# Cross-attention and a routed FFN: context laid out in full on the host, late destinations in two goes, skip weights first, routing spread over units, products turned last

**Profile.** How to read it: one execution, slowest core, us unless ns; L and a number is a source line. 1 busy time by engine, 2 the same in 40 slices (tenths; PEclk the granted TensorE clock), 3 DMA queues, 4 the chain that set the end, 5 groups by cost and what they waited for, 6 DMA issues and landing times. The chain is left out here.

```text
span 433.2 us, 9299 instructions
## 1 busy us (share of the span) xinstructions
PE 403.0 (93%) x2165; PEld 297.3 (69%) x2166; DVE 233.8 (54%) x612; ACT 182.7 (42%) x543; POOL 197.1 (45%) x245
## 2 busy tenths in 40 slices
PE   6699999989989999999889999999999999986993
PEld 6677887868868546556657777777777777754662
DVE  2456758997997386567333433433434334329272
ACT  4424756654454542110034444444444444452552
POOL 2225324328588567757003433434334334335674
PEclk9899999999999999999999999999999999996998
DMA  7987778669998989555323444443444444770758
GB/s 217 260 208 183 169 194 193 159 172 235 283 260 261 341 290 320 193 191 186 88 67 118 118 123 135 120 138 117 118 141 117 130 130 128 250 238 36 244 186 299
DMA packets 45914, 79.69 MB, mean 184 GB/s; under 512 B 6144, under 2 KB 35168, under 8 KB 43840
## 3 DMA queue, kind: packets, MB, share of 16 engines
q1 hardware_dynamic: 39024, 59.57, 50.7%
q0 software_dynamic: 6864, 19.80, 11.9%
HBM read 54.95 MB, written 24.40 MB: 183 GB/s over the span
## 5 line engine op out<-in xcount | busy, mean ns | idle before, releaser
L658 POOL DMA_INDIRECT y_scratch<-toep,dest_i x64 | 61.7, 964 | 115.1 <-ACT toep L483 109.6
L1199 PE MATMUL heads<-w,toep 128*128 x316 | 109.7, 469 | 1.8 <-ACT toep L471 1.1
L1109 PE MATMUL heads<-toep,kv 128*128 128x256 f32 x256 | 78.5, 389 | 6.4 <-DVE kv L689 6.4
L1256 PE MATMUL bank<-w,toep 88*128 x316 | 82.3, 383 | 0.2 <-DVE toep L958 0.2
L1199 PEld LDWEIGHTS heads<-w,toep 128*128 128x128 f32 x316 | 56.4, 190 | 29.8 <-issue 7.8
L602 POOL DMA_INDIRECT rows_scratch<-rows,slot_i x64 | 63.1, 986 | 21.6 <-issue 20.2
L958 DVE COPY toep<-heads 88x256 f32<-88x256 f32 x64 | 26.9, 421 | 62.1 <-PE heads L1209 55.3
L1256 PEld LDWEIGHTS bank<-w,toep 88*128 88x128 f32 x316 | 54.2, 192 | 5.2 <-issue 0.5
L1111 PEld LDWEIGHTS heads<-toep,kv 128*128 128x128 f32 x256 | 48.9, 191 | 6.7
L477 ACT ACTIVATE toep<-heads 128x176 f32<-128x176 f32 x79 | 25.1, 318 | 66.8 <-PE heads L1199 66.8
L703 DVE TENSOR_TENSOR prod<-heads,ctx_rep 128x1024 f32<-128x1024 f32 x32 | 39.1, 1221 | 25.7 <-PE bank L1123 15.5
(11 more groups left out here) (187 smaller groups left out, 502.0 us busy)
## 6 DMA issues: line engine op xcount, KB each, us to landing
ctx_rep<-ctxr_in SPq DMA_DIRECT2D x16, 1024.0 KB, 7.4
toep<-rows_scratch SPq DMA_DIRECT2D x65, 144.0 KB, 2.1
w<-w_in SPq DMA_DIRECT2D x16, 352.0 KB
w<-w_in SPq DMA_DIRECT2D x16, 176.0 KB
rows_scratch<-pad_row SPq DMA_DIRECT2D x17, 144.0 KB
ctx_tr<-ctxt_in SPq DMA_DIRECT2D x16, 128.0 KB, 8.2
toep<-toep_in SPq DMA_DIRECT2D x4, 512.0 KB, 9.2
ctx_n<-ctx_in SPq DMA_DIRECT2D x16, 128.0 KB, 5.9
```

The costliest lines, as they stand in the source:

```text
L658: pool.indirect_dma_start(y_d, bass.IndirectOffsetOnAxis(ap=dest.bitcast(U32), axis=0), y_sb[b], None).then_inc(y_sent[b], 16)
L1109: nc.tensor.matmul(y_ps[par][:, i, :], kv[:, q, 0, h * P:(h + 1) * P], toep[:, q * HH + h, :], start=True, stop=False)
L1199: last = nc.tensor.matmul(up_ps[p], x_tr[p][:, blk, :], w13[:, bass.ds(e, 1), blk, :].rearrange("p a n -> p (a n)"), start=blk == 0, stop= ...
L1256: last = nc.tensor.matmul(dn_ps[p], hid_tr[p][:, c, :], w2[:, bass.ds(e, 1), c, :].rearrange("p a n -> p (a n)"), start=c == 0, stop=c == 1)
```

**Timings so far.**

| what | value |
|---|---|
| median of 3 executions | 437.75 us (435.45 to 437.85) |
| profiled execution, its own time | 434.92 us |
| its span in the profile | 433.2 us |
| busy: TensorE, VectorE, GpSimd, ScalarE | 403.0, 233.8, 197.1, 182.7 us |
| TensorE busy, first 12 us | 7.58 of 12 us |
| TensorE busy, 12 to 30 us | 14.44 of 18 us |
| TensorE busy, 60 to 140 us (units with routing) | 75.51 of 80 us |
| TensorE busy, 225 to 378 us (tiles in the ring) | 153.0 of 153 us |
| TensorE busy, 378 to 400 us (entry into the last tiles) | 15.93 of 22 us |
| TensorE busy, 420 us to the end | 6.14 of 13.2 us |

**Reference program.**

```python
def xattn(v, k, bias, x1, x2, num_heads):        # x1 = x2 = ctx, D = 128, L = 256, 16 heads of 8 channels
    kv = vr[:, :, :, None, :] * x2r[:, :, None, :, :]
    y = irfft(rfft(kv, n=2 * L) * rfft(k, n=2 * L)[None, :, None, None, :], n=2 * L)[..., :L]
    y = y + kv * skip
    return einsum('bhijl,bhil->bhjl', y, x1r).reshape(B, D, L)

def moe(x):                                       # 2048 tokens of 256
    scores = softmax(xt @ Wg.T)                   # 16 experts in 4 groups
    # keep the best 2 groups, then the best 4 experts; combine = their scores
    h = silu(einsum('td,eid->eti', xt, W1)) * einsum('td,eid->eti', xt, W3)
    y = einsum('etd,te->td', einsum('eti,edi->etd', h, W2), combine)
    z = silu(xt @ Ws1.T) * (xt @ Ws3.T) @ Ws2.T
    return y + z

x = x + xattn(layernorm(x), k, fside, ctx, ctx, 8)
x = x + moe(layernorm(x))
```

**Patch.** The host writes the replicated context out (each of its 16 rows 8 times), and its load reads 128 rows in place of a broadcast. The bias is loaded second, and the skip weights are made before the first `kv_blocks` in place of after the first product. The `places` of a batch of routing move to the next unit, `choices` to the third stage, `marks` becomes one reduction; the scatter waits for `placed`, and ScalarE's exponentials come last in their unit. In the steps of the routed tiles TensorE turns the product of tile t-1 behind the down projection of tile t-2, VectorE multiplies before it copies, and ScalarE stores before it copies. The destinations of the last 15 tiles are converted in two goes, four and eleven, and a send waits for its own go.

```diff
+SOON = 4
             def load_rep(u):
                 if u >= 2:
                     sp.wait_ge(prod_ready, (u - 1) * 2)
-                src = ctxr_d[u].unsqueeze(1).to_broadcast([2 * C, C, HH * L])
-                sp.dma_start(ctx_rep[:, u % 2, :, :].rearrange("p h l -> p (h l)"), src).then_inc(cr_in[u % 2], 16)
+                sp.dma_start(ctx_rep[:, u % 2, :, :].rearrange("p h l -> p (h l)"), ctxr_d[u]).then_inc(cr_in[u % 2], 16)
             load_x(0, 2, x_in[0])
+            sp.dma_start(bias_c[:], bias_d).then_inc(bias_in, 16)
             load_tr(0)
             load_toep(0)
             load_n(0)
             load_rep(0)
-            sp.dma_start(bias_c[:], bias_d).then_inc(bias_in, 16)
...
-                if u >= ROUTE0 and (u - ROUTE0) % TB == 0:
-                    exponentials((u - ROUTE0) // TB)
                 if u >= 2:
                     copy_xn(u - 2)
                 if u >= 1:
@@
                     shift1(u + 2)
                     norm1(u + 2)
+                if u >= ROUTE0 and (u - ROUTE0) % TB == 0:
+                    exponentials((u - ROUTE0) // TB)
...
                 copy_up(t, p)
+                store_y(t - 2, p, (t - 2) % DEPTH, (t - 2) // DEPTH)
                 if t > RINGED:
                     copy_h(t - 1, 1 - p)
-                store_y(t - 2, p, (t - 2) % DEPTH, (t - 2) // DEPTH)
...
             def scatter(u, choices):
                 pool.wait_ge(slots_ready, u // TB + 1)
+                pool.wait_ge(placed, u // TB + 1)
...
                 if is_last(t):
-                    pool.wait_ge(last_dest, 1)
+                    pool.wait_ge(last_dest, 1 if t < RINGED + SOON else 2)
...
+            dve.wait_ge(bias_in, 16)
+            dve.wait_ge(const, C_BLOCKS)
+            for i in range(2):
+                nc.vector.tensor_scalar(skip_w[:, i, :], blocks[:], bias_c[:, i:i + 1], None, ALU.mult
+                                        ).then_inc(skipw_ready, 1)
             kv_blocks(0)
...
             def marks(b):
-                then(nc.vector.tensor_tensor(te(b, 4), onehot(b)[:, :, 0, :], onehot(b)[:, :, 1, :], ALU.add))
-                then(nc.vector.tensor_tensor(te(b, 6), onehot(b)[:, :, 2, :], onehot(b)[:, :, 3, :], ALU.add))
-                then(nc.vector.tensor_tensor(te(b, 7), te(b, 4), te(b, 6), ALU.add))
+                then(nc.vector.tensor_reduce(te(b, 7), onehot(b).rearrange("p t k e -> p t e k"), AX_X, ALU.add))
...
-                then(nc.vector.scalar_tensor_tensor(out[:, :, L + E:], te(b, 9), float(TOK),
+                nc.vector.scalar_tensor_tensor(out[:, :, L + E:], te(b, 9), float(TOK),
                                                     io_tok[:, tiles_of(b)].unsqueeze(2).to_broadcast([P, TB, E]),
-                                                    ALU.mult, ALU.add))
+                                                    ALU.mult, ALU.add).then_inc(placed, 1)
...
                 if b >= 0 and stage == 0:
+                    if b >= 1:
+                        places(b - 1)
                     less_max(b)
...
                     keep_groups(b)
                     choose(b)
+                if b >= 0 and stage == 3:
                     choices(b)
-                if b >= 0 and stage == 3:
                     marks(b)
-                    places(b)
                 product(u, 0)
                 if u >= 1:
                     add_x(u - 1)
-                if u == 0:
-                    dve.wait_ge(bias_in, 16)
-                    dve.wait_ge(const, C_BLOCKS)
-                    for i in range(2):
-                        nc.vector.tensor_scalar(skip_w[:, i, :], blocks[:], bias_c[:, i:i + 1], None, ALU.mult
-                                                ).then_inc(skipw_ready, 1)
...
                 take(t, b, before)
+                hidden(t, b % 2, b)
                 if not (isinstance(t, int) and t == 0):
                     copy_h(t - 1, 1 - b % 2)
-                hidden(t, b % 2, b)
                 place(t, b, before)
...
-            for j in range(3):
+            for j in range(LAST):
                 take_last(j)
-            copy_h(RINGED - 1, 1)
-            for j in range(3, LAST):
-                take_last(j)
-            dve.wait_ge(last_taken, LAST)
-            nc.vector.tensor_copy(dest_last[:], picked_last[:, :, 1]).then_inc(last_dest, 1)
+                if j == SOON - 2:
+                    copy_h(RINGED - 1, 1)
+                if j + 1 in (SOON, LAST):
+                    lo = 0 if j + 1 == SOON else SOON
+                    dve.wait_ge(last_taken, j + 1)
+                    nc.vector.tensor_copy(dest_last[:, lo:j + 1], picked_last[:, lo:j + 1, 1]).then_inc(last_dest, 1)
...
                 up(t, p, b)
-                if not (isinstance(t, int) and t == 0):
-                    turn_h(t - 1, 1 - p)
                 if not (isinstance(t, int) and t == LIVE - 1):
                     turn_x(t + 1, 1 - p, (b + 1) % DEPTH, before + 1 if b == DEPTH - 1 else before)
                 if not (isinstance(t, int) and t < 2):
                     down(t - 2, p, (b - 2) % DEPTH)
+                if not (isinstance(t, int) and t == 0):
+                    turn_h(t - 1, 1 - p)
...
-        "ctxr_in": ctx_g.reshape(UNITS, 2 * C, HH * L),
+        "ctxr_in": np.repeat(ctx_g.reshape(UNITS, 2 * C, HH * L), C, axis=1),
```

More of the change, by code:

```diff
@@ L204, in build @@
         counted, pad_ready = sem("counted"), sem("pad_ready")
-        mx_sub, exp_done, sel_ready, rank_done, slots_ready, map_ready = (
-            sem("mx_sub"), sem("exp_done"), sem("sel_ready"), sem("rank_done"), sem("slots_ready"), sem("map_ready"))
+        mx_sub, exp_done, sel_ready, rank_done, slots_ready, map_ready, placed = (
+            sem("mx_sub"), sem("exp_done"), sem("sel_ready"), sem("rank_done"), sem("slots_ready"), sem("map_ready"), sem("placed"))
         scattered, padded = sem("scattered"), sem("padded")
```

**Effect.** New time over old: 0.959, so faster.

The changed kernel takes 418.83 us, the median of ten executions (417.42 to 419.26); the kernel before, timed beside it, takes 436.25 us (433.19 to 438.91, ten executions). The ratio is 0.959 with a 95% interval of 0.9561 to 0.9619: faster by 17.4 us, where 11 were forecast.

A forecast was written before the change was run, and what follows sets the result against it. TensorE was taken to bound the middle and the routed tiles, standing still at the last tiles' entry and the start. The terms 7.5 + 2 + 1 + 0.5 = 11 us off 437.75 gave 427.0 us, between 422.5 and 431.5.

The forecast's parts named there:

- the swapped order: Middle and routed tiles: TensorE is busy almost all the time, so reordered transposes and VectorE's swap give 0 to 1 us.
- the start: Start of the kernel: earlier skip weights and sooner context loads together give 2 us.
- the early destinations: Entry into the last tiles: send of tile 64 no longer held, 5.5 us idle and 2.3 us clock recovered, 7 to 8 counted.
- the units with routing: Units with routing: spreading the work takes a little from VectorE's peaks, 1 us of TensorE's idling there.
- The clock that the forecast counted on: Step after the idle at the last tiles' entry: lower granted clock, 4.87 us against 2.61 next; 2.3 us recovered.
- The layout of the context: Start: if the written-out context moves nearer the weight loads' 316 GB/s, from 230, its two loads land about 2 us earlier.
- The skip weights: Start: TensorE's 2.69 us wait for them goes, but the gain is mostly swallowed unless the context loads land earlier.
- The way to slower: Bias load lands late before the first block product; late copy costs 0.2 us in 79 steps, 16 us: about 446 us.

**Why the prediction was right in direction and too small.**

The forecast was 427.0 us, 11 us off, with a range down to 422.5; the kernel takes 418.83 and is 17.4 us faster. The places that were named are the ones that gained, and two terms of the sum were too small. The step that failed is the reading that TensorE, busy almost all of the time in the routed tiles, leaves the swapped order only scraps: it was put at 0.5 us, and the order gives 2.9 over the routed tiles, 2.1 in the last fifteen and some 0.75 in the first eight. The second is the size of the start, put at 2 us, where 3.7 came. In the profiled executions the 15.9 us are 8.2 for the early destinations (forecast 7.5), 2.9 for the order of the routed tiles (0.5), 3.7 for the start (2) and 1.4 for the units with routing (1), less 0.3 lost in the ring and in the drain. This split takes the destinations first; with the order taken first it is 6.1 and 5.0 in place of 8.2 and 2.9, and the order's term is missed by more. The other 1.5 us to 17.4 is the distance of the two profiled executions from their medians.

**The main cause: the destinations of the last tiles.** Forecast: GpSimd's send of tile 64, the first of the last fifteen, waits until VectorE has picked the destinations of all fifteen, the multiplication queued behind it holds TensorE, and converting four destinations early recovers 7 to 8 us. That was right, and it is the main cause of the 17.4 us. With the old order of the steps the early conversion shortens the stretch from the silu of tile 64 to that of tile 78 from 45.35 to 37.17 us, by 8.2 us. With the conversion alone put back into the changed kernel, GpSimd's send waits 6.04 us, TensorE idles 4.11 us, the next step takes 4.38 us in place of 2.49, the stretch is 6.1 us longer, and the kernel takes 424.09 us, 5.3 more. So the early conversion is worth 5 to 8 of the 17.4 us, according to what else is changed, the largest single part. Nearly all of it reached the end, as forecast: the final sums and stores behind the last tile cost 0.2 us more than before. The clock that the forecast counted on is in the windows of the same stretch, of the kernel before and then of the changed one (the granted clock is the third number from the end):

```profile
395.00:400.00 5.00, 5.00 (x16) 3.47 (x16) 5.00 (x9) 1.97 (x7) 2.53 (x3) 0.61 0.06 26
```

```profile
395.00:400.00 5.00, 5.00 (x26) 3.71 (x25) 3.43 (x6) 3.25 (x11) 3.26 (x5) 1.00 0.37 134
```

**The order of the transposes, taken for scraps.** Forecast: TensorE is always busy in the routed tiles, so turning the product last gives 0 to 1 us in all. For the ring this was right: 52 tiles take 129.48 us with the new order and 129.36 with the old one. For the last fifteen tiles and the first eight it was wrong. The forecast read the busy share, and did not compare the step of the last tiles, which it quoted as 2.61 us, with that of the ring. Two turns of the product in the ring of the kernel before, and two in its last tiles, each with the copy of the turned x and the weight load of the next up projection between them (start, duration, engine, line):

```profile
372.07 0.38 PE L1209 MATMUL heads<-ident,toep 128*88 128x128 f32 x2
...
372.70 0.38 ACT L471 ACTIVATE toep<-bank 128x256 f32<-128x256 f32 x1
...
373.22 0.93 PEld L1199 LDWEIGHTS heads<-w,toep 128*128 128x128 f32 x4
...
374.55 0.38 PE L1209 MATMUL heads<-ident,toep 128*88 128x128 f32 x2
...
404.20 0.38 PE L1209 MATMUL heads<-ident,toep 128*88 128x128 f32 x2
...
404.89 0.38 ACT L471 ACTIVATE toep<-bank 128x256 f32<-128x256 f32 x1 [0.18 <-PE bank L1222]
...
405.51 0.89 PEld L1199 LDWEIGHTS heads<-w,toep 128*128 128x128 f32 x4 [0.26 <-issue]
...
406.80 0.38 PE L1209 MATMUL heads<-ident,toep 128*88 128x128 f32 x2
```

The ring goes by 2.48 us, the last tiles by 2.60 (2.61 from one turn to another of its neighbours). With the old order put back into the changed kernel the late step is 2.61 us again, the stretch of the last tiles 2.1 us longer, the entry into the ring 0.7 us longer, and the kernel takes 420.24 us, 1.4 more. So the new order shortens the late step. The run put back the matching swaps on VectorE and ScalarE with it, and no run separates the three. Why the late step is longer is only read from the rows: ScalarE copies the turned x while only the down projection runs, the copy ends at 405.27 us in the late step, and the weight load of the next up projection begins 0.24 us later, after 0.26 us of idle; in the ring the load follows the copy by 0.14 us and without idle. With the product turned between them the load has no such gap. The profile names no releaser for the idle ("issue"), and no run lengthens that copy by itself, so this reading is not shown. Some 0.8 us of the order's 2.9 are given back in the drain behind the last tile, which takes 10.0 us with the old order and 10.7 with the new.

A busy share of 100% is no proof of a full pipe: in the kernel before the last tiles showed 10.00 of 10 us busy from 400 to 410 us at the step of 2.61 us, in the changed kernel 5.00 of 5 us from 395 to 400 us at 2.49.

**The layout of the context, sized by the wrong rate.** Forecast: the queues at the start might come from 230 GB/s near to the 316 GB/s that the weight loads reach, the two context loads would land 2 us earlier, and start and skip weights together give 2 us. Measured: with the context written out the full queues move 411 GB/s from 8 to 16 us where they move 264 with the broadcast, a load of the context lands in 4.8 us in place of 7.4 (medians), no product waits for its context, and the third block product starts 3.0 us earlier; another 0.7 us comes before the sixth. In the kernel before TensorE waits 0.50 us there for logits that ScalarE copies late; as no single part put back brought the 0.7 us back, its cause stays open. How VectorE stood before its products in the first 140 us, of the kernel before and then of the changed one (releaser: us, times):

```profile
  PE bank L1123: 14.8, 8
  DMA ctx_rep<-ctxr_in: 6.6, 2
  PE heads L1111: 1.6, 2
```

```profile
  PE bank L1123: 18.8, 13
  PE heads L1111: 6.6, 2
```

With the broadcast alone put back the queues fall to 211 GB/s in the same window, TensorE waits 7.4 us for Toeplitz matrices, and the kernel takes 423.74 us (420.26 to 425.94). So the layout is worth some 5 us beside early skip weights, with a wide spread. That is not its share of the 17.4: with the written-out context and the skip weights made late, as before, the third block product starts at 25.86 us, 1.7 earlier than in the kernel before, and the early skip weights give the other 1.3. Why the queues move only half to two thirds as much while rows are read eight times is not settled here. The Trainium skill, page "DMA: Bandwidth & Descriptors", section "Bandwidth", gives 341 GB/s for a load of 1 MB issued from GpSimd and 425 for one of 16 MB; the 411 of the changed kernel's queues, issued from SyncE, lie between them, the 211 with the broadcast far below. The same page, section "Latency and other measured facts", tells of copies between DRAM tensors that fall from 207 to 103 GB/s when the distance of their rows grows from 512 KiB to 4 MiB, and calls its reason, colliding memory channels, an inference; no run here shows whether repeated reads of one row collide in that way.

**The skip weights.** Forecast: their gain is mostly swallowed unless the context comes sooner. With the context early, making them in the old place costs a wait of 1.71 us of TensorE, 1.3 us at the third block product and 1.0 us of the whole (419.56 against 418.55 us in the same set of runs). The condition was right: with the skip weights early and the broadcast put back, the third block product started at 31.93 us, not earlier than the 27.60 of the kernel before.

**The routing.** Forecast: spreading it over the units gives 1 us. With the old routing put back, the profiled execution loses 1.1 us by the first routed tile, so the term was right. The median of that kernel is 421.96 us, 3.1 more than the change; where the other 2 us go in the executions without a trace stays open.

**The way to slower** that was named, a late bias load and a late copy of the turned product, did not happen: the bias landed before 3.8 us, and the copy costs next to nothing in the ring (129.48 us for 52 tiles in place of 129.36).

**What to carry to other kernels.**

When one engine's queue holds two kinds of work, look at what the first item waits for: here a small conversion, placed after fifteen picks and not after four, held a whole pipeline through a queue it has nothing to do with, and behind 5.47 us of idle TensorE ran at a granted clock of 0.61 from 395 to 400 us. Compare the time of one step in each stage of a loop, and not only the busy share; two stages that are both full can differ by 5% in the time of the same step. And where a start is bound by loads, compare the rates of full queues by source: rows that are written out cost space in DRAM, and here a load of the same 1 MB landed in two thirds of the time (4.8 us against 7.4 and 7.7).

**What the runs showed of the hardware.**

While the context is read by a broadcast of rows in DRAM, the full queues of the start move 211 GB/s (the changed kernel with the broadcast) and 264 (the kernel before) from 8 to 16 us, and with the same 1 MB written out, in packets of the same count (45,914 in all), 411. These are rates of all loads in flight: in the kernel before the queues move 195 GB/s from 12 to 14 us and 401 from 14 to 16. The loads of the context alone land in 7.7, 7.4 and 4.8 us (medians). Whether the broadcast also makes the time vary is not shown: the kernels with it ranged over 5.7 us each (433.19 to 438.91 and 420.26 to 425.94) and the changed kernel over 1.8 (417.42 to 419.26), but in seven other executions the kernel before ranged over only 2.3 (433.55 to 435.86), and the changed kernel with the old routing, with rows written out, over 3.2.

TensorE's granted clock at the start is not the same for the same instructions: from 12 to 16 us it was 0.63 in the profiled execution of the change and 1.00 in that with the old order of the routed tiles, whose first 200 us are the same program; the third block product then started at 24.56 and 24.21 us, although the first convolution had begun at 10.60 and 11.91. In both TensorE had waited 2.5 us for the first block product just before. From there to the third block product the execution at the lower clock took 13.96 us, the other 12.30.
